# A graph-and-transformer kernel: expert weights loaded one by one, the middle and the projection in groups, source scatters in five places

### What does this kernel compute?

```python
x = x + gnn0(layernorm(x))   # sum over edges of weight * x[src] into dst, then a two-layer MLP
x = x + ffn0(layernorm(x))   # 8 experts (256 -> 1024 -> 256), top 1, capacity 489 rows each, nan_to_num
x = x + gnn1(layernorm(x))   # typed K, Q, V (19 node types), attention over edges in both directions,
                             # softmax per node, sum, typed Wa, + input, layer norm with typed gamma, beta
x = x + ffn1(layernorm(x))   # slice attention: 8 heads of 64 slices, out projection
```

### What does the change do?

1. MLP: VectorE makes the head of the next tile before it finishes an older one (3 buffers for 2).
2. Experts: unrolled; the weights of expert e+2 are loaded when e's results are out; TensorE turns the inputs of e+1 between e's two products; the second bias is added by VectorE when the result is copied, not by a product with ones. The halves of Wa are loaded and summed (3 types at a time, by VectorE) between experts.
3. Rows of the experts: gathered, cleaned, added and normalized in four groups of tiles (4, 7, 7, 7), with the scaling on ScalarE; the typed scatter follows by groups.
4. Source scatters: chunks 0-7, 8-26 and 27-29 stay at the three old places; 20 scatters go between the K, Q, V tiles and 80 into the first summing pass, one per group; the metadata by source is read in that pass in four pieces. GpSimd's and SyncE's programs of that pass are unrolled.
5. Close: sums, scatter by type and both normalizations by groups; the products that bring bias, beta and gamma to the rows run in bf16 (a float32 split in three) between the projection's tiles.

```diff
+            head(0)
             for step in range(N2 + 2):
-                t = step
-                if t < N2:
-                    if t >= 2:
-                        ve.wait_ge(sem("mlp_ht"), t - 1)
-                    ve.scalar_tensor_tensor(out=HS[t % 2], in0=XN[:, t, :], scalar=epsc, in1=ACC[:, t, 0:D],
-                                            op0=ALU.mult, op1=ALU.add).then_inc(sem("mlp_h"), 1)
+                if step + 1 < N2:
+                    head(step + 1)
...
+            for e in range(EX):
+                s, n = e % 2, e + 2
+                sp.wait_ge(sem("ex_ys"), 4 * (e + 1))
+                sp.dma_start(yout[:, 4 * e:4 * e + 4, :], YB).then_inc(sem("ex_out"), 16)
+                if n < EX:
+                    sp.dma_start(XE[s], xin[:, 4 * n:4 * n + 4, :]).then_inc(sem(f"ex_in{s}"), 16)
+                    sp.dma_start(MW[s][0], w1[:, 2 * n:2 * n + 2, :]).then_inc(sem(f"ex_in{s}"), 16)
+                    sp.dma_start(MW[s][1], w2[:, 8 * n:8 * n + 8, :]).then_inc(sem(f"ex_in{s}"), 16)
+                if 0 < e < len(WAR):
+                    low_half(e)
...
-                        pe.matmul(y, ones[0:1, :], b2e[0:1, ds(e * D, D)], start=False, stop=True).then_inc(sem("ex_y"), 1)
...
+                    ve.tensor_tensor(YB[:, t, :], PS[4 + t][:, 0:D], b2e[:, e * D:(e + 1) * D], ALU.add).then_inc(sem("ex_ys"), 1)
...
+        XGRP = (0, 4, 11, 18, N2)
+        XSUB = ((0, 4), (4, 8), (8, 11), (11, 15), (15, 18), (18, 22), (22, N2))
...
         def kvq_pool(pool):
+            for c in range(CL, CK):
+                pool.wait_ge(sem(f"r2_in{c % 4}"), 16 * (c // 4 + 1))
             for it in range(TT):
+                n = it // 2 - 1
+                if it % 2 == 0 and 0 <= n < CC * (CK - CL):
+                    c = CL + n // CC
+                    scatter_src(pool, c, n % CC, R2[c % 4])
...
-            pipe(pool, [(0, weigh)])
+            if o:
+                pipe(pool, [(0, weigh)])
+                return
+            for g in range(NG):
+                weigh(g // SL, g % SL)
+                if g < CC * (NCK - CK):
+                    c, k = CK + g // CC, g % CC
+                    if k == 0:
+                        pool.wait_ge(sem(f"r2_in{c % 4}"), 16 * (c // 4 + 1))
+                    scatter_src(pool, c, k, R2T[c % 4])
+                    if k == 2 and CK < c < NCK - 3:
+                        src_tail_load(pool, c + 3)
...
             for it in range(TT):
                 if it + 1 < TT:
                     turn(it + 1)
                 project(it)
+                if it + 2 < 25:
+                    rows(pe, it + 2)
...
-            scatter_src_pool(pool, 0, 10)
+            scatter_src_pool(pool, 0, 8)
             route_pool(pool)
-            scatter_src_pool(pool, 10, 34)
+            scatter_src_pool(pool, 8, 27)
             expert_rows_pool(pool)
-            wa_pool(pool)
-            scatter_src_pool(pool, 34, NCK)
+            scatter_src_pool(pool, 27, CL)
             types_pool(pool)
             kvq_pool(pool)
+            for c in range(CK, CK + 4):
+                src_tail_load(pool, c)
```

More of the change, by code:

```diff
@@ L156, in build @@
         R2 = [ar(9600 + 1280 * j, CC * REC) for j in range(4)]
+        CL, CK = 30, 32
+        R2T = [BIGR[:, NT * SROW + CC * REC * j:NT * SROW + CC * REC * (j + 1)] for j in range(4)]
         def loads_of(eng, ap_row, maxv, etype):
@@ L467, in build, with meta_sync @@
         MP = (13, 4)
         MG = NG // MP[0]
[L470 to L477, removed]
+        def meta_sync(sp):
+            for s in range(3):
+                sp.wait_ge(sem(f"rd_sent{s}"), 16 * CC * len(range(s, NCK, 3)))
+                sp.wait_ge(sem(f"raw_out{s}"), 16 * len(range(s, NCK, 3)))
+            for q in range(MP[0]):
+                if q:
+                    sp.wait_ge(sem("meta0"), 16 * q)
+                meta_piece(sp, 0, q)
@@ L478, in meta_sync, with meta_piece @@
+        def meta_piece(sp, o, q):
             v = rec_tab[o].rearrange("(b p) c -> p b c", p=P)
             n = NB // MP[o]
[L480 to L483, removed]
+            sp.dma_start(META[o][:, n * q:n * q + n, :], v[:, n * q:n * q + n, R_META:R_META + 4]).then_inc(sem(f"meta{o}"), 16)
@@ L485, in pipe, with src_tail_load, src_sent_sync @@
+        def src_tail_load(pool, c):
+            if c >= CK + 4:
+                pool.wait_ge(sem(f"r2_sent{c % 4}"), 16 * CC * (c // 4))
+            pool.dma_start(R2T[c % 4], rec_raw[c * P:(c + 1) * P, :]).then_inc(sem(f"r2_in{c % 4}"), 16)
+        def src_sent_sync(sp):
+            for j in range(2):
+                sp.wait_ge(sem(f"r2_sent{j}"), 16 * CC * (CK // 4))
         def pipe(eng, stages):
@@ L834, in experts_sync @@
             sp.wait_ge(sem("moe_in"), 16 * 25)
[L836 to L851, removed]
@@ new lines, in experts_sync, with low_half @@
+            wa = A["L1_gnn_Wa"].rearrange("t (k p) n -> p t k n", p=P)
+            def low_half(j):
+                if j:
+                    sp.wait_ge(sem("wa_sum"), j)
+                t0, n = WAR[j]
+                for k in range(2):
+                    sp.dma_start(WLOW[:, 0:n, k * D:(k + 1) * D], wa[:, t0:t0 + n, 2 + k, :]).then_inc(sem("wa_in"), 16)
+            for s in range(2):
+                sp.dma_start(XE[s], xin[:, 4 * s:4 * s + 4, :]).then_inc(sem(f"ex_in{s}"), 16)
+            for k in range(2):
+                sp.dma_start(WSR[:, :, k * D:(k + 1) * D], wa[:, :, k, :]).then_inc(sem("wa_in"), 16)
@@ new lines, in experts_tensor, with turn @@
+        def experts_tensor(pe):
+            def turn(e):
+                s = e % 2
+                pe.wait_ge(sem(f"ex_in{s}"), 48 * (e // 2 + 1))
+                if e:
+                    pe.wait_ge(sem("ex_xts"), e)
+                    pe.wait_ge(sem("ex_xts2"), e)
+                for k in range(2):
+                    for t in range(4):
+                        ins = pe.transpose(PS[k][:, t * P:(t + 1) * P], XE[s][:, t, k * P:(k + 1) * P], ident[:, :])
+                    ins.then_inc(sem("ex_xt"), 1)
+            turn(0)
+            for e in range(EX):
+                s = e % 2
+                pe.wait_ge(sem("ex_xts"), e + 1)
+                pe.wait_ge(sem("ex_xts2"), e + 1)
+                for f in range(8):
+                    if e or f >= 2:
+                        pe.wait_ge(sem("ex_hs"), 8 * e + f - 1)
+                    for k in range(2):
+                        ins = pe.matmul(PS[2 + f % 2][:, :], MW[s][0][:, k, f * P:(f + 1) * P], XET[:, k, :],
+                                        start=(k == 0), stop=(k == 1))
+                    ins.then_inc(sem("ex_h"), 1)
+                if e + 1 < EX:
+                    turn(e + 1)
+                pe.wait_ge(sem("ex_hs"), 8 * (e + 1))
+                if e:
+                    pe.wait_ge(sem("ex_ys"), 4 * e)
+                for t in range(4):
+                    y = PS[4 + t][:, 0:D]
+                    for f in range(8):
+                        ins = pe.matmul(y, HM[:, f, t * P:(t + 1) * P], MW[s][1][:, f, :], start=(f == 0), stop=(f == 7))
+                    ins.then_inc(sem("ex_y"), 1)
@@ L884, in experts_scalar @@
         def experts_scalar(act):
             act.wait_ge(sem("b1T_sb"), 1)
[L887 to L900, removed]
@@ L902, in experts_scalar @@
-            run(act, EX // 2, body)
-        def experts_vector(ve):
[L905 to L918, removed]
@@ L920, in build, with turned @@
-        YG = BIGR[:, 0:NT * D].rearrange("p (t d) -> p t d", d=D)
-        OFF = ar(0, NT * D, dt=I32)
-        TENK = ar(NT * D, 2)
+            def turned(e):
+                act.wait_ge(sem("ex_xt"), 2 * e + 1)
+                if e:
+                    act.wait_ge(sem("ex_h"), 8 * e)
+                act.activation(XET[:, 0, :], PS[0][:, :], ACT.Copy).then_inc(sem("ex_xts"), 1)
+            turned(0)
+            for e in range(EX):
+                for f in range(8):
+                    act.wait_ge(sem("ex_h"), 8 * e + f + 1)
+                    if f == 0 and e:
+                        act.wait_ge(sem("ex_y"), 4 * e)
+                    act.activation(HM[:, f, :], PS[2 + f % 2][:, :], ACT.Relu, bias=b1T[:, 8 * e + f:8 * e + f + 1]).then_inc(sem("ex_hs"), 1)
+                if e + 1 < EX:
+                    turned(e + 1)
@@ new lines, in experts_vector, with turned @@
+        def experts_vector(ve):
+            def turned(e):
+                ve.wait_ge(sem("ex_xt"), 2 * e + 2)
+                if e:
+                    ve.wait_ge(sem("ex_h"), 8 * e)
+                ve.tensor_copy(XET[:, 1, :], PS[1][:, :]).then_inc(sem("ex_xts2"), 1)
+            turned(0)
+            ve.wait_ge(sem("gw"), 32)
+            for e in range(EX):
+                if e:
+                    t0, n = WAR[e - 1]
+                    ve.wait_ge(sem("wa_in"), 32 * (e + 1))
+                    ve.tensor_tensor(WSR[:, t0:t0 + n, :], WSR[:, t0:t0 + n, :], WLOW[:, 0:n, :], ALU.add).then_inc(sem("wa_sum"), 1)
+                if e + 1 < EX:
```

(225 more changed lines are left out.)

325 lines of the change are left out of this document (141 added, 184 removed).

### What did one profiled run look like?

The page is one execution under the profiler, slowest core; times in us unless marked ns, Lnnn a source line. Parts: engine busy times, 40 slices in busy tenths (PEclk is TensorE's granted clock), DMA queues, the critical chain, the costliest instruction groups (busy, mean ns, idle before and its releaser), DMA issues.

```text
span 4488.0 us, 57931 instructions
## 1 busy us (share of the span) xinstructions
PE 2749.5 (61%) x13804; PEld 1878.1 (42%) x13804; DVE 2543.2 (57%) x5123; ACT 1624.9 (36%) x4283; POOL 2727.8 (61%) x2589
## 2 busy tenths in 40 slices
PE   3200005555555782067777869886777878876598
PEld 1000004333453451023444447774444457765346
DVE  7645545555440003434999975557999955552753
ACT  1111100000021110013666657775666657763031
POOL 3777777777677776846777734446777724446100
PEclk6555557777787896588999989998999989997598
DMA  8333349333433544387999955557899945554000
GB/s 338 145 141 141 137 133 256 105 105 105 102 125 108 208 155 145 67 225 230 276 276 275 275 140 143 141 143 212 273 271 272 257 111 142 140 131 128 13 1 29
DMA packets 763466, 742.24 MB, mean 165 GB/s; under 512 B 385207, under 2 KB 650639, under 8 KB 763232
## 3 DMA queue, kind: packets, MB, share of 16 engines
q1 hardware_dynamic: 640820, 395.52, 30.7%
q0 software_dynamic: 115760, 316.99, 23.9%
q10 hardware_dynamic: 6672, 27.26, 1.5%
HBM read 481.29 MB, written 267.14 MB: 167 GB/s over the span
## 4 chain that ended last, share of the span: by engine, by line
DVE 23%; PE 21%; issue 19%; POOL 10%; DVEq 7%; DMA 4%; SPq 2%; ACT 1%; POOLq 0%; ACTq 0%
DVE BIGR L1244 11%; POOL AR L1467 6%; PE ps L575 5%; DVE AR L1264 5%; DVEq L1260 4%; PE ps L870 3%; PE ps L879 3%; POOL rec_src L462 2%; DVE BIGR L555 1%; DMA AR<-typ_x 1%; PE ps L2047 1%; PE ps L1846 1%; PE ps L1853 1%; DVE AR L546 1%; DMA BIGR<-in_L_ffn_w 1%
## 5 line engine op out<-in xcount | busy, mean ns | idle before, releaser
L1220 POOL DMA_INDIRECT AR<-kv_tab,META x832 | 792.4, 952 | 270.2 <-issue 252.1
L1467 POOL TENSOR_TENSOR AR<-AR 128x896 f32<-128x896 f32 x208 | 351.2, 1688 | 522.1 <-ACT AR L1527 522.1
L437 POOL DMA_INDIRECT rec_dst<-AR,slot_e x400 | 441.4, 1103 | 185.6 <-issue 121.7
L1444 DVE TENSOR_TENSOR BIGR<-BIGR,ps 128x260 f32 x832 | 353.5, 425 | 303.9 <-PE ps L1500 155.2
L1244 DVE TENSOR_REDUCE BIGR<-ps 128x8 f32<-128x1024 f32 x416 | 507.5, 1221 | 16.4 <-PE ps L1353 1.1
L462 POOL DMA_INDIRECT rec_src<-AR,slot_e x400 | 422.3, 1056 | 125.3 <-issue 121.7
L575 PE MATMUL ps<-AR 128*128 128x256 f32 x832 | 303.9, 530 | 289.2 <-issue 198.6
L529 POOL DMA_INDIRECT AR<-xn_tab,META x416 | 397.2, 955 | 132.6 <-issue 121.6
L1500 PE MATMUL ps<-AR 128*128 128x260 f32 x1664 | 426.2, 400 | 80.0 <-POOL AR L1467 70.3
L575 PEld LDWEIGHTS ps<-AR 128*128 128x128 f32 x832 | 210.7, 265 | 383.0 <-issue 323.4
L1500 PEld LDWEIGHTS ps<-AR 128*128 128x128 f32 x1664 | 298.7, 191 | 170.4 <-DVE BIGR L1444 127.1
(11 more groups left out here) (409 smaller groups left out, 5818.1 us busy)
## 6 DMA issues: line engine op xcount, KB each, us to landing
v_dst<-AR SPq DMA_DIRECT2D x104, 384.0 KB, 4.1
AR<-v_dst SPq DMA_DIRECT2D x104, 384.0 KB, 3.5
v_src<-AR SPq DMA_DIRECT2D x104, 384.0 KB, 4.9
AR<-v_src SPq DMA_DIRECT2D x104, 384.0 KB, 3.5
AR<-in_W_qvk SPq DMA_DIRECT2D x44, 608.0 KB
rec_dst<-BIGR ACTq DMA_DIRECT2D x1, 26624.0 KB, 90.3
rec_raw<-AR SPq DMA_DIRECT2D x40, 640.0 KB, 3.0
AR<-rec_raw POOLq DMA_DIRECT2D x40, 640.0 KB, 4.3
```

What stands on the lines that cost most here:

```text
L437: pool.indirect_dma_start(rec_tab[0], bass.IndirectOffsetOnAxis(ap=slot_e[0][:, c * CC + k:c * CC + k + 1].bitcast(U32), axis=0), RD[s][0] ...
L1220: pool.indirect_dma_start(KVR[s][:, u, 0:KV], None, kv_tab, bass.IndirectOffsetOnAxis(ap=META[o][:, g * U + u, 0:1].bitcast(U32), axis=0)) ...
L1444: ve.tensor_tensor(a, a, PS[4 + u][:, 0:SROW], ALU.add).then_inc(sem("add"), 1)
L1467: pool.tensor_tensor(v, v, VB[s][:, :, D:SROW].unsqueeze(3).to_broadcast([P, U, H1, DK]), ALU.mult).then_inc(sem("pv"), 1)
```

### How long did it take before?

| | |
|---|---|
| median of 3 runs | 4485.64 us (4477.07 to 4495.2) |
| the profiled execution | 4489.73 us, span in the profile 4488.0 us |
| TensorE busy / weight loads | 2749.5 us (61%) / 1878.1 us |
| VectorE busy | 2543.2 us (57%) |
| ScalarE busy | 1624.9 us (36%) |
| GpSimd busy | 2727.8 us (61%) |
| granted TensorE clock, mean | 0.81 |
| chain that ended last | VectorE 23%, TensorE 21%, issue 19%, GpSimd 10%, DMA 4% |

### What happened to the run time?

Faster: a run takes 5.8% less time than it did.

The changed kernel takes 4223.45 us (median of 4 runs, 4221.93 to 4225.31) against 4483.45 us for the kernel before (4477.07 to 4495.2): ratio 0.9417, 95% interval 0.9397 to 0.9438, so 260 us less. The profiled execution of the changed kernel has a span of 4219.7 us and a mean granted clock of 0.817.

What follows compares the result with a forecast made beforehand. The change was taken to act on three stretches between the edge passes and at the end, where engines take turns: 60 + 110 + 30 + 45 - 8 - 12 = 225 us off 4485.6, some 4260 us, 80% between 4195 and 4325.

Steps and rivals of the forecast that it cites:

- the forecast of 60 us: Experts: hiding most of three weight waits, dropping bias products and turning inputs early would together save 60 us.
- three waits on weights: Between pairs of experts TensorE waits for weights; loading each expert's weights as its buffer comes free saves about 45 us.
- the term of 15 us: Experts: dropping 32 bias products (0.64 us each) and turning inputs early saves about 15 us after new waits.
- Rows behind the experts: Experts' end to first typed projection, 225 us: gathers, scatters and typed rows staying take 110 to 120; saved 110 us.
- Middle MLP: Middle layer: TensorE waits 1.31 us per tile for VectorE's head, about 5 at a normalization; issuing one ahead saves about 30.
- Close: After the projection, 130 us: row products go under it, grouped normalizations still need about 80 us of VectorE; saved 45 us.
- Given back: Moved scatters cost about 8 us in the projection; scatters and metadata in four pieces cost 12 us in the first summing pass.

### Why was the prediction right in its sum and wrong in how it made it?

I forecast 4260 us (4195 to 4325) and faster with near certainty; 4223.45 us was measured, 260 us less than before instead of 225.

**The main cause: GpSimd's queue in the middle.** From the routing to the typed products, 1312 to 1717 us, GpSimd now works without a gap, and what is taken out of its list there shortens the kernel. GpSimd sends 400 scatters of source records, in program order with the routing, the row gathers and the typed scatters, at one instruction per 1.28 us. The change takes 100 of them out of the middle and puts them where GpSimd idles. With only these put back the kernel took 4348.7 us, 125 us more, about half of the gain. In their new places they cost next to nothing: with them gone from there, the typed products were 5.2 us shorter (155.4 us, in another run without them 158.2; 160.6 to 164.4 in three kernels with them) and the stretch from the first score pass to the scatter of the sums 3.4 us. That stretch varies as much between kernels with the same pass (1930.8 and 1935.4 us without the scatters, 1933.0 to 1935.0 with them), so its share can't be told from zero. I had named this placement only for the rows behind the experts. That the scatters beside the experts bound that stretch too was left out.

**Stages added up as if each had its own time.** I counted the experts as 60 us because TensorE waited for weights, and added that to the rest. Beside the experts GpSimd's scatters run as a second lane, and the later lane sets the start of the row gather. Undoing the experts' rebuild cost 76.5 us with the scatters out of the way, but only about 7 us with all of them back (4355.9 against 4348.7 us, intervals that overlap). Before the change both lanes were about as long: GpSimd had ended its scatters there at 1701 us and waited 17 us for the experts. In that kernel a shorter experts' lane alone could start the gather at most some 17 us earlier, and a shorter scatter lane alone not at all. That the forecast of 60 us was reached, and passed, was luck: the change shortens both lanes, which I had not priced.

With the scatters and the experts both undone the kernel was still 129 us faster than the kernel before (4355.9 against 4484.6 us). Between the two profiled executions it is 125 us, and of these 66 lie behind the experts, 39 in the close, 11 in the passes and their ends and 11 ahead of the gather, less 2 in the typed products.

**Experts, mis-sized.** Of the 60 us forecast, 45 were for three waits on weights, and 15 for the dropped bias products and the early turning of inputs, net of new waits. The experts went from 327 us (1386.5 to 1713.7) to 236 us (1351.9 to 1588.3), 91 us. The three waits were 43.9 us, as forecast, and new ones came to 1.7; the term of 15 us is the one that was too small, by some 30. An expert that did not wait for weights took 33.8 us before (1423.09 to 1456.93) and now 28.9 (mean of six, 1386.03 to 1559.55), which is 39 us over eight experts; the rest came after the waits, where the products were longer. Of the 91 us the last 15 were hidden, since GpSimd's scatters ended at 1606. In the run whose weights were loaded by pairs again, the first product after a wait of 15.07 us took 16.37 us instead of 13.97, and the granted clock was 0.54 in the 16 us that hold the wait and 0.82 in the 16 us after them, against 1.00 in a stretch between waits.

**Rows behind the experts, nearly right.** 110 us forecast, by counting what stays on GpSimd's list (110 to 120 us); from the gather to the typed products 105.7 were saved, and 116.0 of 221.7 us stayed. The trace splits the saving: 65 us by the source scatters in this stretch (60 of them in 109 us, now 30 in 44), 31 by the sum of Wa and its wait, which left GpSimd, and about 12 by the metadata's reading, now in the summing pass; the gathers took 3 us more. Of the 65 us, only 39 are the 30 scatters that left: with the 60 put back the stretch took 155.3 us. I had not seen that the other 26 or so come from four scatters that stood still before, told below. The shares of Wa and of the metadata were read from the traces and not run by themselves.

**Middle MLP, mis-sized.** 30 us forecast from one wait of 1.31 us per tile; making the head one step ahead took TensorE's products of the stage from 133 us (1201.6 to 1334.3) to 93 (1202.1 to 1295.2), and undone alone it cost 37.7 us. Between normalizations a tile went from 4.07 to 2.60 us (TensorE's transposes start at 1289.42 and 1293.49 before, at 1228.83 and 1231.43 after), 1.47 us that come to 37 over 25 tiles, where I had counted the one wait (33 over 25 tiles) and then rounded down. The timeline of TensorE in the changed kernel, where the wait is gone:

```profile
1228.83 0.42 PE L669 MATMUL ps<-ident,AR 128*128 128x128 f32 x2
...
1231.43 0.41 PE L669 MATMUL ps<-ident,AR 128*128 128x128 f32 x2
```

This gain too needed the scatters moved: with 100 of them ahead of the routing the routing scatter started at 1339.6 us, 6 us earlier than before, instead of 33.

**Close, right.** 45 us forecast, 42.7 measured from the scatter of the sums to the end. From the projection's last product to the end of the normalizations took about 82 us (3920.8 to 4002.4), where before the row products and the normalizations took 130 us; the stretch from the scatter of the sums to that last product took 7 us more (103.2 for 96.3). One thing is left to gain: before, the first slice products ran at 4252 us, ahead of the last normalized tiles. Now ScalarE finishes all 25 tiles before it turns the first for the slices, and TensorE waited 12.86 us for that turn. Outside the 42.7 us lies a gain that I had not named: with the sums made by groups GpSimd waited 8.3 us for the first of them instead of 19.2, which is most of the 12.7 us saved in the passes and their ends. The close was read from the traces and not run by itself.

**Given back, too large.** 20 us forecast; the typed products took 4.4 us longer than before and the passes lost nothing. The mechanism was as forecast: GpSimd's wait of about 2.1 us before each multiplication took in one scatter (1.00 us), and 0.7 to 0.9 us of it were left.

The misses mostly went one way, and they make up the difference: 18 us more than forecast from the routing scatter to the row gather, 3 ahead of that scatter and 28 in the typed products and the passes, less 4 in the rows and 2 in the close. They come to 43 us between the two profiled spans (268 us), 35 between the medians (260 us).

### What carries over to other kernels?

Where several engines work side by side up to one point, write down each lane's own end before pricing a change to one of them; a gain on one lane is worth at most the time by which it ends after the other, and changes that are worth little alone can be worth a lot together. An engine that issues many small transfers in program order is such a lane even when its busy share is no higher than that of others (here 64%): look where it runs back to back in the chain, and move its transfers to stretches where each of its own operations still waits longer than one transfer takes. Test pairs of changes by undoing one, the other and both: only the third run tells lanes from a sum.

### What did the runs show of the hardware that I had not expected?

Four of GpSimd's scatters in the kernel before took 6.88 to 10.35 us each, where most take 0.98. Each lay beside long operations of VectorE over 6656 elements per partition, and each ended within a microsecond after one of these. The timeline of the kernel before, VectorE and GpSimd:

```profile
1775.62 13.80 DVE L944 COPY_PREDICATED BIGR<-AR 128x6656 f32<-128x6656 int32 x1
1782.89 10.35 POOL L462 DMA_INDIRECT rec_src<-AR,slot_e  x1 [0.30 <-issue]
1789.49 3.63 DVE L942 TENSOR_SCALAR AR<-BIGR 128x6656 int32<-128x6656 f32 x1
1793.19 7.51 DVE L944 COPY_PREDICATED BIGR<-AR 128x6656 f32<-128x6656 int32 x1
1793.54 8.00 POOL L462 DMA_INDIRECT rec_src<-AR,slot_e  x1 [0.30 <-issue]
1800.77 7.09 DVE L946 TENSOR_TENSOR AR<-BIGR 128x6656 int32<-128x6656 f32 x1
1801.84 6.88 POOL L462 DMA_INDIRECT rec_src<-AR,slot_e  x1 [0.30 <-issue]
1807.94 7.51 DVE L948 COPY_PREDICATED BIGR<-AR,valid 128x6656 f32<-128x6656 int32 x1
1809.03 7.24 POOL L462 DMA_INDIRECT rec_src<-AR,slot_e  x1 [0.30 <-issue]
```

These four took 33.4 us (1782.89 to 1816.27) where four at 1.28 us take 5.1: 28 us lost. The runs bear this out: with the changed kernel's cleaning and all 60 scatters back in this place, the 60 took 83.0 us (1736.96 to 1819.93) instead of 108.0 (1782.89 to 1890.9). The first VectorE copy is itself 13.80 us for 7.51 in the others, while GpSimd's own sum of Wa ran. In the changed kernel the cleaning, written with partly other operations, runs in pieces of at most 1024 elements, and a transfer beside it takes at most 1.76 us (timeline, same engines):

```profile
1616.53 1.23 DVE L1009 SCALAR_TENSOR_TENSOR AR<-BIGR,AR 128x1024 f32<-128x1024 f32 x1
1616.98 1.66 POOL L961 DMA_INDIRECT BIGR<-moe_out,rowof_m  x1 [0.31 <-issue]
...
1618.60 1.30 DVE L1013 COPY_PREDICATED BIGR<-AR 128x1024 f32<-128x1024 int32 x1
1618.95 1.74 POOL L961 DMA_INDIRECT BIGR<-moe_out,rowof_m  x1 [0.30 <-issue]
```

The Trainium skill, page "SBUF — State Buffer", section "Who interferes with whom", says that VectorE and GpSimd share one pair of ports which one of them holds as an exclusive lock. The two traces agree with that: scatters of 6.88 to 10.35 us end with VectorE's long operation, and shorter operations leave 1.66 and 1.74 us. The operations that the four ended with are a TENSOR_SCALAR, two COPY_PREDICATED and a TENSOR_TENSOR; none of them was run by itself.

The granted clock of TensorE fell during a wait of 15 us, and the next product took longer. In the run whose experts' weights were loaded by pairs again (timeline of TensorE, then busy time by stretches with the granted clock PEclk):

```profile
1391.10 13.97 PE L896 MATMUL ps<-AR,BIGR 128*128 128x512 f32 x32 [0.83 <-ACT AR L915]
...
1438.08 1.97 PE L884 MATMUL ps<-ident,AR 128*128 128x128 f32 x8 [15.07 <-DMA BIGR<-in_L_ffn_w]
1440.88 16.37 PE L896 MATMUL ps<-AR,BIGR 128*128 128x512 f32 x32 [0.83 <-issue]
```

```profile
1424.00:1440.00 16.00, 1.92 (x8) 1.57 (x8) 0.00 (x0) 0.60 (x1) 12.34 (x15) 0.54 1.00 351
1440.00:1456.00 16.00, 15.17 (x31) 6.75 (x31) 2.45 (x2) 4.55 (x7) 12.64 (x13) 0.82 0.76 267
1392.00:1406.00 14.00, 13.22 (x32) 5.66 (x31) 0.66 (x1) 5.50 (x8) 10.95 (x12) 1.00 0.31 104
```

(Columns: stretch, length, busy us of TensorE, weight loads, VectorE, ScalarE and GpSimd, granted clock, DMA share, GB/s. A clock of 1.00 is the higher of TensorE's two levels, 2.4 GHz, 0.50 the lower, 1.2 GHz; 0.54 and 0.82 are means over stretches with both.) The three waits of that run took 15.07, 13.98 and 13.54 us, and the first products after them 16.37, 16.59 and 16.93 us, 2.4 to 3.0 us more than 13.97. In the changed kernel, without such waits, the clock was 0.97 over the experts.
